# Products of the identity behind the TensorE stages of the MLP and typed passes of a graph network

## The diff under test

A helper `fill(times)` multiplies the identity by itself into PSUM bank 7, which nothing reads. In each `step` of TensorE it is called after the transposes in, after the MLP's products (MLP pass alone), and after the transposes back: 6 products at each place in pass 1 (18 for each superchunk), none in pass 2, 12 at each of two places in passes 3 and 4 (24 for each superchunk). It is called in the steps that only drain a pass as well.

```diff
+FILL = (0, 6, 0, 12, 12)
...
+                def fill(times):
+
+                    for _ in range(times):
+                        nc.tensor.matmul(bank(7, P), ident[:, :], ident[:, :], start=True, stop=True)
...
                 def step(s, c, k, live):
...
                         last.then_inc(s_turn, 1)
+                    fill(FILL[q])
                     multiply_some(s, c, k, live, range(0, 4 if mlp else 5))
...
                         last.then_inc(s_wsum, 1)
                     if mlp:
+                        fill(FILL[q])
                         multiply_some(s, c, k, live, range(4, 7))
...
                         last.then_inc(s_back, 1)
+                    fill(FILL[q])
                     multiply_some(s, c, k, live, range(7 if mlp else 5, JA))
```

## The program it belongs to

```python
msg = x[src] * norm[:, None];  agg = segment_sum(msg, dst)          # L0, ahead of the edge passes
h = relu(concatenate([xi, xj - xi]) @ W1 + b1)                      # L1, the MLP on every edge
h = relu(h @ W2 + b2);  out = segment_max(h, dst)                   # pass 1
msg = feat[src] * weight[:, None];  neigh_sum = segment_sum(msg, dst)   # L2, pass 2
for b in range(4): m += comp[edge_type][:, b:b+1] * (x[src] @ basis[b])
agg = segment_sum(m * inv_deg[:, None], dst)                        # L3, twice: the typed passes 3 and 4
```

## Where the time went without the edit

| | |
|---|---|
| time before, median of 3 | 9248.04 us (9247.78 to 9251.18) |
| profiled execution, its own time | 9245.87 us |
| its span | 9244.1 us |
| GpSimd busy (share of the span) | 6640.8 us (72%) |
| TensorE matmul busy | 4824.4 us (52%) |
| VectorE busy | 4360.1 us (47%) |
| ScalarE busy | 1836.9 us (20%) |

### One profiled run, no edit

How to read it: one execution, slowest core, us unless ns; L and a number is a source line. 1 busy time by engine, 2 the same in 40 slices (tenths; PEclk the granted TensorE clock), 3 DMA queues, 4 the chain that set the end, 5 groups by cost and what they waited for, 6 DMA issues and landing times. The chain is left out here.

```text
span 9244.1 us, 122041 instructions
## 1 busy us (share of the span) xinstructions
PE 4824.4 (52%) x31058; PEld 3529.0 (38%) x31058; DVE 4360.1 (47%) x8620; ACT 1836.9 (20%) x5090; POOL 6640.8 (72%) x6391
## 2 busy tenths in 40 slices
PE   3688756666666638888887422222223322222221
PEld 3577645555555536666665211111111111111110
DVE  9799856666666665555555322222222222222222
ACT  0577623333333300000000200000001100000000
POOL 9444367777777767777777677777777677777777
PEclk9999966555555579999998655555555555555555
DMA  7000023443433313232332322222222322222222
GB/s 296 28 16 15 23 80 106 106 107 108 108 108 108 104 48 79 77 79 77 79 78 70 106 66 65 66 65 66 65 66 80 88 66 66 66 66 65 66 65 59
DMA packets 491879, 728.06 MB, mean 79 GB/s; under 512 B 143187, under 2 KB 206035, under 8 KB 488932
## 3 DMA queue, kind: packets, MB, share of 16 engines
q0 software_dynamic: 204288, 216.96, 12.8%
q1 hardware_dynamic: 159948, 245.16, 8.4%
q10 hardware_dynamic: 127584, 265.22, 7.5%
HBM read 421.77 MB, written 305.03 MB: 79 GB/s over the span
## 5 line engine op out<-in xcount | busy, mean ns | idle before, releaser
L776 POOL DMA_INDIRECT gat<-typed_table,idx x3128 | 2959.0, 946 | 1012.5 <-issue 952.3
L776 POOL DMA_INDIRECT gat<-node_table,idx x2835 | 2803.8, 989 | 906.7 <-issue 818.9
L1704 PE MATMUL ps<-ident,gat 128*128 128x128 f32 x3136 | 925.7, 393 | 3726.0 <-DVE gat L1298 3059.2
L1704 PEld LDWEIGHTS ps<-ident,gat 128*128 128x128 f32 x3136 | 444.0, 188 | 4148.5 <-issue 4136.6
L863 ACT COPY dmp<-ps 128x256 f32<-128x256 f32 x1568 | 587.7, 375 | 5206.5 <-PE ps L1736 5176.4
L1293 DVE COPY idx<-srct_i 128x4 int32 (+1 forms) x784 | 156.9, 200 | 2927.9 <-DMA gat<-typed_table,idx 2927.8
L1672 PE MATMUL ps<-big 128*128 128x320 bf16 x8820 | 1360.2, 309 | 51.1 <-DVE big L1257 51.1
L1672 PEld LDWEIGHTS ps<-big 128*128 128x128 bf16 x8820 | 887.1, 101 | 391.5 <-issue 49.3
L1736 PE MATMUL ps<-ident,scn 128*128 128x128 f32 x3136 | 934.7, 395 | 6.7 <-DVE scn L1328 2.3
L1328 DVE TENSOR_TENSOR_SCAN scn<-flags,scn,ps 128x256 f32<-128x256 bf16 x1176 | 871.5, 741 | 0.6 <-PE ps L1704 0.4
L1736 PEld LDWEIGHTS ps<-ident,scn 128*128 128x128 f32 x3136 | 563.8, 225 | 309.7 <-issue 297.4
(11 more groups left out here) (287 smaller groups left out, 6359.1 us busy)
## 6 DMA issues: line engine op xcount, KB each, us to landing
scan_rows<-dmp ACTq DMA_DIRECT2D x784, 256.0 KB, 2.4
flags<-keep_and_type_rows SPq DMA_DIRECT2D x980, 128.0 KB
spread_table<-tsl ACTq DMA_DIRECT2D x101, 576.0 KB, 16.1
shared<-spread_table SPq DMA_DIRECT2D x196, 288.0 KB, 3.5
gat<-typed_table,idx POOLq DMA_INDIRECT x3128
gat<-node_table,idx POOLq DMA_INDIRECT x2835
typed_table<-shared SPq DMA_DIRECT2D x20, 1280.0 KB, 4.6
group_rows<-node_group_rows SPq DMA_DIRECT2D x98, 128.0 KB
```

The source lines that it names most:

```text
L776: nc.gpsimd.indirect_dma_start(gat[:, k, g // ST, g % ST, :], None, table[:, :], bass.IndirectOffsetOnAxis(ap=idx[:, k, g:g + 1], axis=0)) ...
L1704: last = nc.tensor.transpose(by_edge(bank(b, SH), g), gat[:, k, g, :, :].rearrange("p t d -> p (t d)"), ident[:, :])
```

## Measured

The edit cost 10.5% of the run time.

The changed kernel took 10219.84 us (median of 8 runs, 10217.68 to 10222.18) against 9250.23 us for the kernel before (8 runs): a ratio of 1.1047, 95% interval 1.1035 to 1.1059. It is slower by 970 us.

A forecast was written before the change was run, and what follows sets the result against it. GpSimd's gathers, 5.0 us per superchunk, were taken to bound the MLP and typed passes, not TensorE. Only the three pass ends added time, 10 to 23 us less a little for faster transposes, giving 9261 us, range 9246 to 9300.

The forecast's parts named there:

- the price of one added product: TensorE, MLP and typed passes: each added product costs about 0.21 us at the low clock, an estimated 0.107 at the high.
- the 0.2% that was held most likely: Whole kernel: time within 0.2% of the kernel before, chance 0.69, against faster 0.04 and slower 0.27.
- What sets the pace: MLP and typed passes: GpSimd's four gathers make a superchunk of 5.0 us; a faster TensorE clock buys nothing.
- The test of fit: TensorE against GpSimd's 5.0 us: typed 6.0 at low clock, 3.0 at high; MLP 7.3 and about 3.7.
- The clock: MLP and typed passes: TensorE falls behind, works without rest, and its clock should rise from 0.53 and 0.50.
- The fall after a rest: MLP and typed passes: the risen clock perhaps falls after a rest; slack of seven superchunks carries such swings.
- The rival: Clock stays low: typed passes cost 1 us on each of 784 superchunks, MLP about 2 on 392; near 10,800; no separate chance.
- The end of each pass: Last dump before end rows: products add 3.9 to 7.7 us typed, 5.1 to 10.2 MLP, a microsecond of each hidden.

## Looking back

### Why the prediction was wrong

Forecast were 9261 us, 9246 to 9300, and most likely no change; measured were 10219.84 us against 9250.23, 10.5% slower. The main cause of the measured outcome: in the MLP pass and the two typed passes TensorE now has more work for each superchunk (512 edges) than GpSimd, even at the full clock, because each added product is two matmul instructions. A typed superchunk became 52 matmul instructions of 0.112 us, 5.80 us, where GpSimd's four gathers take 5.0; an MLP superchunk became 5.80 us where it took 5.05. TensorE is busy 800 of 800 us at a granted clock of 1.00. With five sixths of the products, 44 instructions and 4.9 us for a typed superchunk, the kernel took 9311.99 us.

**The step that failed: the price of one added product.** The forecast took it from float32 transposes, 0.21 us at the low clock and 0.107 at the high one. The transpose was priced about rightly: an instruction took 0.112 us. But a transpose is one matmul instruction and a plain float32 product is two, so a product takes 0.223 us at the high clock, and 24 of them 5.4 us and not 2.6. With transposes in place of the products, at the same places and in the same number, the kernel took 9292.32 us. That lies inside the forecast's range, but partly by luck: 33.0 of the 48.6 us by which its trace is longer are in the MLP pass, for a cause that the forecast did not have (below), and even this kernel is 0.43% slower, outside the 0.2% that was held most likely. The hint on the product stood in the page of the kernel before: the MLP makes one product with the second weight matrix for each of 392 superchunks, and the row counts 784.

```profile
L1721 PE MATMUL ps<-shared,bd_w 128*128 128x256 f32 x784 | 405.5, 619 | 4.4 <-ACT wgt_inv L857 4.0
L1713 PE MATMUL ps<-ident,shared 128*128 128x128 f32 x1568 | 406.5, 413 | 0.0
```

The second line is the control: four transposes for each superchunk, and 1568 is four times 392. With two instructions for a product the sum would have been (48 + 4) times 0.107, 5.6 us against 5.0, slower at any clock. The Trainium skill, page "FP8 and Floating Point Precision", section "TensorE Precision Notes", has true FP32 take four passes through the array. The trace agrees, since 0.223 us for 128 columns is near four times 128 columns at 2.4 GHz, 0.213 us.

**What sets the pace, right.** The forecast said that GpSimd's gathers pace these passes and a faster clock buys nothing. With half of the products a typed pass made 641 gathers in 800 us at a granted clock of 0.96, and the kernel before made 641 at 0.50. The test of fit, TensorE's time for a superchunk against GpSimd's, was right as well; it failed by the price that was put into it.

**The clock, right in direction.** The forecast let it rise once TensorE works without rest: from 0.53 and 0.50 it went to 1.00 in both kinds of pass. The Trainium skill, page "TensorE: Matmul & The Clock Gate", section "What's actually happening", says that the throttled state is the default and activity releases it. The trace agrees. The fall after a rest, which the forecast left open, hardly came: 0.96 in the typed passes with half as many products, where TensorE rested 243 of 800 us.

**The rival, near the size of the loss by chance.** A loss of about a microsecond for each typed superchunk was forecast only for a clock that stays low, 10,800 us in all. The clock did not stay low, and the loss came at the full clock: 0.81 us on each of 784 typed superchunks (5.80 against 4.99) and 0.75 on each of 392 in the MLP pass (5.80 against 5.05) make about 930 of the 970 us. The likeness has a plain reason: one instruction at the low clock, 0.21 us, costs nearly what two cost at the high clock, 0.223.

**The end of each pass, mis-sized where TensorE lags.** The forecast gave 10 to 23 us for the three ends together. In the changed kernel about 40 us are left for them beside the 930 (an estimate, by difference). GpSimd's wait for the last dump of the last pass went from 7.72 to 55.33 us, but most of that is the backlog of the last superchunks and is in the 930 already. Where TensorE keeps up the sum came out within its range and one term did not: with transposes in place of the products these waits grew by 3.9 and 6.6 us in the typed passes, within the 2.9 to 6.7 forecast for each, and by 1.3 us in the MLP pass, where 4.1 to 9.2 were forecast.

**A term that was not in the sum.** With half as many products the MLP pass took 35.3 us more, though TensorE rested there for 172 of 800 us. Over the whole pass its 1564 gathers took 981 ns in the mean instead of 959, which is 34 of the 35.3 us; the last section says which gathers grew. So even filling that fits was not free: 9293.09 us, ratio 1.0043.

### What to carry to other kernels

Before pricing added instructions from a row, divide the row's count by the number of calls in the code: a float32 product and a float32 transpose of the same shape differ by a factor of two here, and the counts said so. Filling an idle engine to lift its clock can only help where that engine's time reaches the end (no kernel here gained by it), and it turns into a loss as soon as the filled engine's time for one round passes that of the engine that sets the pace; the change from nearly free to ten per cent lay between 44 and 52 instructions for each typed superchunk. Look for the limiting engine first: GpSimd's gathers waited for nothing that the profile shows, and never for TensorE, so a faster TensorE had nothing to win.

### What the runs showed of the hardware that was not expected

- The float32 product as two matmul instructions, each with its own weight load: 6609 matmuls and 6608 loads for 138 superchunks with 24 products each. No run took apart whether the matmul or its load sets the 0.112 us.
- Transposes alone raise the clock. With transposes as filling, TensorE runs nothing but float32 transposes from 8000 to 8800 us, in a typed pass, and the granted clock was 0.96, as with half as many products; before it was 0.50.
- The same busy share stood at two clocks: the MLP pass before was 69% busy (550 of 800 us) at a granted clock of 0.53, the typed pass with half of the products 70% busy (557 of 800 us) at 0.96.
- Gathers in the MLP pass grow longer when TensorE is filled, whether TensorE then rests or not: in 800 us of it 958 ns before, 978 with half as many products, 980 with five sixths, and 980 with transposes, while those of the typed passes stay at 944 to 945. The traces show which ones grow. In each of the five kernels, every gather of the MLP pass that took over 1 us (97 of 1564 before, 185 with half, 180 with transposes, 289 with five sixths, 338 in the changed kernel) starts while VectorE runs one of two instructions, the last scan (line 1330; 1328 before) or the product with the type mask (line 1316; 1314 before). Both take two inputs from SBUF. The gathers that start beside any other VectorE instruction of that pass, such as the first two scans, which read PSUM, or beside none, took 943 to 948 ns in the mean and never over 1 us. The 992 ns in the typed pass of the changed kernel are of the same kind: 452 of its 453 gathers over 1 us in the two typed passes start while VectorE scales the gathered rows, line 1300, again with two inputs from SBUF. One of each in the MLP pass, with half as many products:

```profile
2500.65 0.75 DVE L1330 TENSOR_TENSOR_SCAN scn<-flags,scn,shared 128x256 f32<-128x256 bf16 x1 [0.46 <-ACT shared L857]
...
2500.84 1.32 POOL L778 DMA_INDIRECT gat<-node_table,idx  x1 [0.30 <-issue]
...
2503.65 0.72 DVE L1310 TENSOR_TENSOR_SCAN shared<-flags,shared,ps 128x256 f32<-128x256 bf16 x1
...
2503.71 0.94 POOL L778 DMA_INDIRECT gat<-node_table,idx  x1 [0.30 <-issue]
```

What the filling changes would then be when VectorE runs these instructions, and so which gathers meet them. That last step is argued: no run moved VectorE's instructions alone.
